# A group-norm and depthwise-convolution kernel: the first channels' rows asked for through two DMA queues instead of one

### Which function is being tuned?

```
x: (32, 384, 56, 56) float32
n   = (x - mean) / sqrt(var + 1e-5)      # mean, var over groups of 12 channels of one image
out = x + dw7x7(n) + dw5x3(n) + dw3x5(n)
        + dw7x1(dw1x7(n)) + dw5x1(dw1x5(n)) + bias   # dw = depthwise, padded to the same size
```

### What does the change do?

`load_own` moves out of the sync engine's block and takes the engine as an argument. The sync engine asks for channels 0, 2, 4, 6, 8 and 10 of the first group, ScalarE for 1, 3, 5, 7, 9 and 11, right behind its request for the weights. Transfers, destinations and semaphores stay the same.

```
+        def load_own(eng, i):
+
+            eng.dma_start(xin[:, 0, i, HALO:HALO + PIX],
+                          bass.AP(x.tensor, i * H * W, [[C * H * W, B], [PIX, Q], [1, PIX]])).then_inc(own_loaded[i], 16)
+
...
         @block.sync
...
-            def load_own(i):
-
-                sp.dma_start(xin[:, 0, i, HALO:HALO + PIX],
-                             bass.AP(x.tensor, i * H * W, [[C * H * W, B], [PIX, Q], [1, PIX]])).then_inc(own_loaded[i], 16)
-
-            for i in range(CG):
-                load_own(i)
+            for i in range(0, CG, 2):
+                load_own(sp, i)
...
         @block.scalar
...
             act.dma_start(packed[:, :, :].rearrange("p c n -> p (c n)"),
                           bass.AP(weights.tensor, 0, [[CHUNK * N_WEIGHTS, NB], [1, CHUNK * N_WEIGHTS]])).then_inc(weights_loaded, 16)
+            for i in range(1, CG, 2):
+                load_own(act, i)
             act.wait_ge(warm_set, 1)
```

### What does the profiler show before the change?

How to read it: one execution, slowest core, us unless ns; L and a number is a source line. 1 busy time by engine, 2 the same in 40 slices (tenths; PEclk the granted TensorE clock), 3 DMA queues, 4 the chain that set the end, 5 groups by cost and what they waited for, 6 DMA issues and landing times.

```text
span 183.7 us, 5082 instructions; the slowest of 8 cores (182.6 to 183.7 us)
## 1 busy us (share of the span) xinstructions
PE 162.5 (88%) x1940; PEld 153.7 (84%) x1940; DVE 150.5 (82%) x263; ACT 146.0 (79%) x188; POOL 151.0 (82%) x208
## 2 busy tenths in 40 slices
PE   0096979989897899999998999999989999999991
PEld 0042769879896899999998999999989999999990
DVE  6788755899799999999899999999994757575752
ACT  6840288999997799799977987999869879999630
POOL 7899938958999899997969899979597999875440
PEclk9999999999999999999999999999999999999999
DMA  5999999999999999988999589999989548080485
GB/s 138 229 294 355 286 204 316 365 280 301 339 311 289 345 325 203 361 189 240 348 234 374 125 241 271 390 346 277 230 334 300 89 150 263 31 330 10 176 321 206
DMA packets 16779, 47.85 MB, mean 260 GB/s; under 512 B 2462, under 2 KB 3915, under 8 KB 16756
## 3 DMA queue, kind: packets, MB, share of 16 engines
q1 hardware_dynamic: 14097, 43.12, 72.0%
q0 software_dynamic: 1152, 2.77, 9.8%
q10 hardware_dynamic: 1507, 1.64, 2.8%
HBM read 28.05 MB, written 19.47 MB: 259 GB/s over the span
## 4 chain that ended last, share of the span: by engine, by line
PE 57%; DMA 18%; DVE 14%; SPq 6%; issue 2%; ACT 1%; ACTq 1%; DVEq 0%
PE cps L1057 25%; PE tps L1024 18%; DMA xin<-in_x_dram 15%; PE cps L1068 12%; DVE xL L904 5%; SPq L412 4%; DMA bias_strip<-bstrip 3%; DVE bns L850 3%; DVE xin L912 2%; PE tps L1021 1%; PE cps L1061 1%; DVE bns L859 1%; ACT rstrip L760 1%; DVE tmp L893 1%; DVE spread L873 1%
## 5 line engine op out<-in xcount | busy, mean ns | idle before, releaser
L1057 PE MATMUL cps<-band,xT 122*128 122x168 f16 (+1 forms) x864 | 76.2, 232 | 0.7 <-ACT y L730 0.5
L708 ACT ACTIVATE xT<-tps 120x1280 f16<-120x1280 f32 x47 | 58.1, 1237 | 11.6 <-PE tps L1021 11.6
L628 POOL TENSOR_TENSOR xin<-xin,y 128x490 f32<-128x490 f32 x47 | 53.4, 1135 | 14.6 <-DVE xin L912 13.4
L904 DVE TENSOR_TENSOR xL<-tps,xT 120x1152 f16<-120x1152 f32 x47 | 63.2, 1345 | 1.8 <-ACT xT L708 1.8
L1057 PEld LDWEIGHTS cps<-band,xT 122*128 122x128 f16 x864 | 62.5, 97 | 2.0 <-issue 1.0
L1024 PE MATMUL tps<-ident,z 128*120 128x128 f32 x432 | 55.1, 273 | 4.6 <-DVE xL L904 3.2
L1024 PEld LDWEIGHTS tps<-ident,z 128*120 128x120 f32 x432 | 46.7, 137 | 5.7 <-issue 4.6
L700 ACT ACTIVATE z<-xin,norm 128x720 f32<-128x720 f32 x48 | 47.8, 997 | 0.1
L1068 PE MATMUL cps<-band,xL 122*128 122x168 f16 (+1 forms) x432 | 45.9, 232 | 0.0
L912 DVE SCALAR_TENSOR_TENSOR xin<-cps,chan,xin 128x378 f32<-128x378 f32 (+1 forms) x44 | 26.7, 608 | 18.1 <-PE cps L1068 17.7
L850 DVE BATCH_NORM_STATS2 bns<-xin 128x6 f32<-128x448 f32 x63 | 36.1, 610 | 1.0 <-DMA xin<-in_x_dram 1.0
(11 more groups left out here) (91 smaller groups left out, 105.3 us busy)
## 6 DMA issues: line engine op xcount, KB each, us to landing
out_dram<-xin SPq DMA_DIRECT2D x47, 392.0 KB, 11.9
xin<-in_x_dram SPq DMA_DIRECT2D x18, 560.0 KB, 14.9
xin<-in_x_dram SPq DMA_DIRECT2D x18, 476.0 KB, 14.8
xin<-in_x_dram SPq DMA_DIRECT2D x12, 392.0 KB, 9.3
band<-taps_strip POOLq DMA_DIRECT2D x24, 112.5 KB, 7.9
rband<-rest_strip ACTq DMA_DIRECT2D x9, 105.0 KB
out_dram<-xin ACTq DMA_DIRECT2D x1, 392.0 KB, 2.8
rband<-rest_strip SPq DMA_DIRECT2D x3, 105.0 KB
```

Source lines behind the costliest of these rows:

```text
L628: nc.gpsimd.tensor_tensor(xs, xs, y[:, i % 2, :].rearrange("p (r w) -> p r w", w=WIDTHS[1]), ALU.add).then_inc(sum_done, 1)
L708: nc.scalar.activation(xT[0:KP, i % 3, :], tps[0:KP, i % 2, 0:(NT + 1) * P], ACT.Copy).then_inc(hi_ready, 1)
L904: nc.vector.tensor_tensor(xL[0:KP, i % 3, :], tps[0:KP, i % 2, 0:NT * P], xT[0:KP, i % 3, 0:NT * P], ALU.subtract).then_inc(lo_ready, 1)
L1057: nc.tensor.matmul(dst[:, :, col:col + cols], xT[0:KB, i % 3, t * P:(t + 1) * P], mats[part][:, :, off:off + cols], start=(t, part) == (sp ...
```

### What were the times without the change?

| | before |
|---|---|
| median of 3 runs | 186.91 us (186.75 to 187.0) |
| span of the profiled execution, slowest core | 183.7 us (cores 182.6 to 183.7) |
| granted TensorE clock | 0.995 to 1.000 |
| PE busy | 162.5 us (88%) |
| DVE busy | 150.5 us (82%) |
| POOL busy | 151.0 us (82%) |
| ACT busy | 146.0 us (79%) |
| sync engine's DMA queue (q1) | 43.12 MB, 72.0% of 16 engines |
| GpSimd's DMA queue (q0) | 2.77 MB, 9.8% |
| ScalarE's DMA queue (q10) | 1.64 MB, 2.8% |

### What was predicted before the run?

The prediction saw DMA engines nearly full and the last-ending chain running through row requests behind the bias save. Late bands and rows +3.3 us, slack and earlier first rows -1.0 us: +2.3 us, so 189.2 us, range 186.8 to 191.6.

### Did it help?

The kernel now needs 2.5% more time.

The changed kernel took 190.89 us (median, 190.72 to 191.33), the kernel before, run beside it, 186.83 us: a ratio of 1.0246 (95% interval 1.0209 to 1.0283), by the medians 4.1 us slower. The ratios in this document are the ones on record with each run and not quotients of the medians (here that quotient is 1.0217), and where single executions were far above the others of their kernel (205.37 us with narrow requests, 192.0 us with the first bands fetched by the sync engine) the time and the ratio leave them out.

What follows compares the result with a forecast made beforehand.

Steps and rivals of the forecast that it cites:

- No bandwidth to be won from a second queue: DMA engines while the first group's rows arrive: close to full, at most 0.3 us back from 5.0 to 7.5 us.
- Six requests of 0.72 us delay ScalarE by 4.3 us: ScalarE, between the weights' request and all other work: 4.3 us of issuing, saves out about 3.3 us later.
- 1.07 us of slack: ScalarE's slack ahead of the taps' save, 9.78 - 8.71 us, set against the added issuing.
- The saves may wait behind the rows: ScalarE's queue: saves stand behind six row transfers and may wait for those until about 20 us.
- Three things hang on the saves: Sync engine's next requests 3 us late, GpSimd's taps' band request at 18.5 to 20 us, PE's first convolution needing both bands.
- one term of 3.3 us: Late bands and late rows of group 1 behind the saves: +3.3 us in the sum.
- 1.0 us taken back by slack: PE's slack in the first 55 us and slightly earlier first rows: -1.0 us in the sum.

Runs made afterwards that it cites:

- narrow requests: Kernel before plus six requests on ScalarE's queue behind the weights' request, 128 pieces of 8 bytes each, into an unread tile: 186.98 us, ratio 1.005.

### Why the prediction had the direction right and the size too small

The main cause of the measured 4.1 us: the save of the taps' strips (filter values that are written to DRAM and that GpSimd fetches back as bands for TensorE), 47 KB on ScalarE's queue, landed at about 22 us, behind the odd channels' rows (2.4 MB) that the change had put ahead of it in that queue. GpSimd, which works in order, stood still for it for 5.44 us, so its part of the first group's norm came at 28.20 us instead of 24.12, and TensorE began its transposes at 31.05 us instead of 27.17, after 4.51 us without work, on five of the eight cores of the profiled execution with a clock that had fallen (1.2 instead of 2.4 GHz on the slowest). With GpSimd held for 4.9 us by added memsets in the kernel before, and all queues left as they were, the time was 190.62 us, a ratio of 1.0237 (1.0184 to 1.029), against 1.0246 (1.0209 to 1.0283) for the change.

Point by point, in the order of the forecast of 189.2 us:

- **No bandwidth to be won from a second queue: right.** The DMA share from 5.0 to 7.5 us is 0.86 after, 0.88 before, and with only three of the odd channels on ScalarE's queue the ratio was 0.9988 (0.9953 to 1.0023). The first rows were not in earlier either: VectorE closed their statistics at 22.66 us, against 22.37 before. The Trainium skill, "DMA: Bandwidth & Descriptors", section "Issuing engines are not separate DMA queues", says that DMAs from any engine end up on the same 16 DMA engines and that several issuing engines only save time on issuing. The shares agree.
- **Six requests of 0.72 us delay ScalarE by 4.3 us: right (4.67 us), but the step from there to the saves failed.** The forecast took 1.07 us of slack off and had the taps' save go out at 13.1 us, as if it stood behind ScalarE's busy time. It went out at 10.14 us, 0.36 us later than before, while the zeroing ahead of it in the program had not started. Issuing requests and executing activations are not one line of work in this trace. With six requests of 8 bytes a piece on ScalarE's queue and all rows left on the sync engine's, which cost ScalarE the same 4.6 us, the ratio was 1.005: issuing is at most a small part.
- **The saves may wait behind the rows: the right mechanism, sized too small.** The forecast let this count up to 20 us and had GpSimd go on at 18.5 to 20 us. It went on at 22.27 us, once the rows were in; the last pair of channels was taken up by VectorE's statistics from 20.64 us. The taps' save took about 12 us from its request instead of less than 7.3. The Trainium skill, "DMA: Bandwidth & Descriptors", section "Queues, rings and completion order", says that each DMA engine takes the descriptors of a ring (its part of a queue) in ring order. The runs agree: with the requests of 8 bytes ahead of it the save had landed within 7.3 us, with the rows ahead of it it took 12.
- **Three things hang on the saves: the ranking was wrong.** The forecast added one term of 3.3 us for late bands and late rows of the second group of channels, group 1. No band ended a wait of TensorE between 20 and 60 us on the slowest core. The sync engine's requests were late, at 23.15 us instead of 18.25, but with the requests of 8 bytes 2 to 3 us of such lateness went with a loss of only 0.5%, 0.9 us. The term belonged to GpSimd: behind its wait stood 5.9 us of other work before the norm, and 1.18 us of idle time could not take up 5.2 us of delay; 5.2 - 1.2 = 4.0 us is what the norm moved (4.1). With the first bands fetched by the sync engine, so that GpSimd waits for no save, the norm was back at 24.6 to 25.3 us and the transposes started by 28.34 us on all cores.
- **The clock was missing from the sum.** TensorE's idle time ahead of the transposes grew from 1.3 to as much as 4.5 us, and the granted clock from 30 to 35 us was 0.51 on the slowest core. With 60 more small matmuls in the idle time, and the save still late, no core fell: 188.67 us, a ratio of 1.012 (1.0058 to 1.0181). So the half clock is about half of the loss by the ratios, 1.5 of 4.1 us by the medians. As the time is that of the slowest core, it is enough that some cores fall. The Trainium skill, "TensorE: Matmul & The Clock Gate", section "What's actually happening", says that the clock is gated to 1.2 GHz unless recent activity releases it; the granted clock and the transposes' 4.07 us against 2.15 agree.
- **1.0 us taken back by slack: not seen where it was put.** With the clock kept up by those matmuls, the transposes start 2.9 to 4.0 us late, and the cores' spans are 3.0 us longer on average than before (186.2 against 183.2 us), so nearly all of a late start reaches the end. The two errors, the clock left out and 1.0 us taken off, go the same way, which is why 2.3 us were forecast and 4.1 measured.
- **That the measured 190.89 us lies inside the stated range of 186.8 to 191.6 is in part luck.** The 3.3 us were put on bands and rows, and stood in for a lateness that came by another path. On the path that did cost the time the forecast had GpSimd go on at 18.5 to 20 us instead of 17.04, with 1.18 us of idle time to take up: by these numbers 0.3 to 1.8 us, where 4.1 us were measured at the norm.

What stays open: how much the late rows of group 1 would cost by themselves. With the bands moved to the sync engine the ratio was still 1.0123 (1.0014 to 1.0231), with VectorE waiting 1.56 us for such rows on the slowest core and a granted clock of 0.66 there from 60 to 65 us, but the sync engine also had more to issue in that kernel.

### What carries over to other kernels?

A queue is picked for what comes behind a transfer as much as for the transfer: here 2.4 MB of loads were put ahead of a 47 KB save in one queue, and the engine that waited for the save waited for the loads. Ask then which engine waits, and list all that stands behind its wait in program order, since the loss here was the lateness of the first needed thing there, and not of the data that was waited for. And where a delay opens an idle time ahead of TensorE's work, price the clock as well: here it was between a third and a half of the loss.

### What did the runs show that was not expected?

- A DMA request overtook an activation that stands ahead of it in ScalarE's program: the taps' save went out at 10.14 us, the zeroing of the bands ahead of it started at 11.53 us.
- The length of the idle time did not decide alone whether a core fell to half clock. In the kernel after, one core was idle for 3.76 us ahead of the transposes and did them in 2.15 us; with three odd channels on ScalarE's queue, another was idle for 2.04 us and took 3.56 us, at a granted clock of 0.81 from 30 to 35 us. What did decide was not found.
- The first channels' row requests cost the same to issue whether a piece is 3,136 bytes or 8 bytes long: 4.67 and 4.55 us for six.
